# A decoder layer on one core: slot scores written on column halves, running sums by a scan, and the slot exponential bounded after it is taken

### Which function is being tuned?

```python
H, DK, M, CLAMP = 16, 128, 64, 32.0
q, k = _rope(hs @ Wq.T), _rope(hs @ Wk.T)            # per head, 256 x 128
s = jnp.clip(hs @ Ws1.T @ Ws2.T + bs2, -CLAMP, CLAMP)  # per head, 256 x 64 slots
z = jax.lax.cumlogsumexp(s, axis=2)                  # over the tokens
es, enz = jnp.exp(s), jnp.exp(-z)
A = jnp.where(mask, jnp.einsum('bhtd,bhjd->bhtj', q, k) * DK ** -0.5, 0.0)
ok = enz * jnp.einsum('bhtj,bhjm->bhtm', A, es)      # slot scores
qv = jax.nn.softmax(ok, axis=-1)
W2 = jnp.where(mask, jnp.einsum('bhtm,bhjm->bhtj', qv * enz, es), 0.0)
o = jnp.einsum('bhtj,bhjd->bhtd', W2, v)
o_g = o * lax.rsqrt(mean(o * o) + EPS) * g_norm_weight * (g * sigmoid(g))
x = _layernorm(x + o_g.reshape(B, T, H * DK) @ Wo.T)
```

### What was edited?

- Slot scores: es becomes the stationary operand, the causal scores move, and each head writes its own half of PSUM's partitions (64 columns of the array), so the result stands with the slots on the partitions. Two transposes turn it back for the softmax, and the probabilities are multiplied by the inverse sums after they are turned.
- Sums of es: a VectorE scan along the tokens in place of four matmuls and a split of es.
- Slot exponential: ScalarE reads PSUM directly, and GpSimd bounds the result between exp(-32) and exp(32); VectorE clips nothing.
- Softmax: VectorE takes the negated maximum, and ScalarE's exponential subtracts it as a bias and sums, in four instructions.
- GpSimd takes the sine product of q and the low part of the next key weights over from VectorE. The orders of all engines' steps change, and the slots use the PSUM bank of q.

```diff
 def slot_scores(u, b):                       # TensorE
-    for h in range(2):
-        m = slice(h * M, (h + 1) * M)
-        pe.matmul(ps_p[:, h * M:(h + 1) * M], at[:, h, 0:P], es[:, b % 2, m], start=True, stop=True)
-        pe.matmul(ps_p[:, (2 + h) * M:(3 + h) * M], at[:, h, P:T], es[:, b % 2, m], start=True, stop=False)
-        mm = pe.matmul(ps_p[:, (2 + h) * M:(3 + h) * M], at[:, h, T:T + P], es[:, b % 2, P + h * M:P + (h + 1) * M], start=False, stop=True)
+    pe.wait_ge(po_es, u + 1)
+    heads = [slice(h * M, (h + 1) * M) for h in range(2)]
+    for h, m in enumerate(heads):
+        pe.matmul(ps_p[m, 0:T], es[:, b % 2, m], at[:, h, 0:T], start=True, stop=False)
+    for h, m in enumerate(heads):
+        mm = pe.matmul(ps_p[m, P:T], es[:, b % 2, P + h * M:P + (h + 1) * M], at[:, h, T:T + P], start=False, stop=True)
+def turn_scores(u):
+    pe.wait_ge(ve_ok, u + 1)
+    for tt in range(TT):
+        mm = pe.transpose(ps_ok[:, tt * P:(tt + 1) * P], okT[:, tt * P:(tt + 1) * P], ident)
-def slot_sums_high(n): ...
-def slot_sums_low(n): ...
 # TensorE, a step that is neither the first nor the last
 scores(u)
-project_qk(u + 1, np_, nb)
+project_q(u + 1, np_, nb)
 slot_scores(u, b)
-turn_outputs(u - 1)
+project_k(u + 1, np_, nb)
+turn_scores(u)
 slots(u + 1, np_, nb)
-project_vg(u + 1, np_, nb)
-turn_probs(u)
-project_out(u - 1, ..., [0])
-slot_sums_high(u + 1)
+project_vg(u + 1, np_, nb, 0)
+turn_outputs(u - 1)
+project_vg(u + 1, np_, nb, 1, range(0, 1))
+turn_probs(u)
+project_vg(u + 1, np_, nb, 1, range(1, KT))
 token_weights(u, b)
-slot_sums_low(u + 1)
-project_out(u - 1, ..., [1])
+project_out(u - 1, ...)
 outputs(u, b)
 # ScalarE
-act.activation(es[:, b % 2, :], sc[:, :], ACT.Exp)
-copy(esh[:, :], es[:, b % 2, 0:T])
-act.activation(ee[:, :], okm[:, :], ACT.Exp, scale=float(DK) ** -0.5)
-copy(qeT[:, :], ps_qet)
+act.activation(raw_es[:, :], ps_s, ACT.Exp)
+for g in range(4):
+    act.activation(ee[:, g // 2, m], ps_ok[:, g * M:(g + 1) * M], ACT.Exp, bias=nmx[:, g:g + 1], accum_out=sume[:, g:g + 1])
+# order: exp_scores(u), swap_k(u + 1), exp_slots(u + 1), outputs_turned(u - 1), values and gate_tanh of u + 1
 # VectorE
-ve.tensor_tensor(heads(qsin), heads(swq), sin2, ALU.mult)
-ve.tensor_scalar(sc[:, :], ps_s, CLAMP, -CLAMP, ALU.min, ALU.max)
-ve.tensor_tensor(esl[:, :], es[:, b % 2, 0:T], esh[:, :].bitcast(F32), ALU.subtract)
-ve.tensor_reduce(sume[:, :], groups(ee[:, :]), AX, ALU.add)
-ve.reciprocal(enz[:, :], ps_c)
-low_k(p + 1)
+ve.tensor_tensor_scan(cum[:, :], e, e, 0.0, ALU.add, ALU.bypass)      # e = es[:, b % 2, T:2 * T]
+ve.reciprocal(enzT[:, :], cum[:, :])
+ve.scalar_tensor_tensor(out=okT, in0=ps_p, scalar=DK ** -0.5, in1=enzT, op0=ALU.mult, op1=ALU.mult)
+ve.tensor_reduce(nmx[:, :], groups(ps_ok), AX, ALU.max, negate=True)
+ve.tensor_tensor(qeT[:, :], ps_qet, enzT[:, :], ALU.mult)
 # GpSimd
-po.tensor_tensor(okm, ok, mx, ALU.subtract)
-po.tensor_tensor(qe, ee, enz, ALU.mult)
+def clip(n, b):
+    po.wait_ge(ac_es, n + 1)
+    after(po, pe_w2, 2 * (n - 1))
+    po.sem_inc(po_raw, 1)
+    po.tensor_scalar(es[:, b % 2, :], raw_es[:, :], ES_HIGH, ES_LOW, ALU.min, ALU.max)
 inverse_root(u - 1)
+rotate_q(u + 1)          # now with the sine product of q
+clip(u + 1, (b + 1) % B)
+rotate_k(u + 1)
 low_wo(p)                # b == 1
 low_q(p + 1)             # b == 2
+low_k(p + 1)
+low_vg(p + 1)
-rotate(u + 1)
```

More of the change, by code:

```diff
@@ L27 @@
+import math
 import numpy as np
@@ L51 @@
 CLAMP = 32.0
+ES_LOW, ES_HIGH = math.exp(-CLAMP), math.exp(CLAMP)
 EPS = 1e-5
@@ L105, in decoder_layer @@
         gate = sb("gate", [P, 2, TT, 2 * DK])
-        sc = sb("sc", [P, 2 * T])
+        raw_es = sb("raw_es", [P, 2 * T])
         es = sb("es", [P, 2, 2 * T])
[L109 to L112, removed]
+        cum = sb("cum", [P, T])
+        enzT = sb("enzT", [P, T])
         at = sb("at", [P, 2, 384])
         wt = sb("wt", [P, 2, 384])
[L115 to L118, removed]
+        okT = sb("okT", [P, T])
+        ee = sb("ee", [P, TT, P])
         qeT = sb("qeT", [P, T])
-        mx = sb("mx", [P, 4])
+        nmx = sb("nmx", [P, 4])
         sume = sb("sume", [P, 4])
@@ L183, in decoder_layer @@
         s1_cp, s1_last = sem("s1_cp"), sem("s1_last")
[L184 to L193, removed]
+        pe_q, pe_k, pe_s, pe_vg, pe_a, pe_p, pe_okt, pe_qet, pe_w2, pe_o, pe_ogt, pe_wo = (
+            sem("pe_" + n) for n in ("q", "k", "s", "vg", "a", "p", "okt", "qet", "w2", "o", "ogt", "wo"))
+        ac_swq, ac_swk, ac_at, ac_ogh, ac_es, ac_exp, ac_val, ac_th, ac_sq = (
+            sem("ac_" + n) for n in ("swq", "swk", "at", "ogh", "es", "exp", "val", "th", "sq"))
+        ve_ss, ve_zs, ve_ze, ve_at, ve_og, ve_qcos, ve_kcos, ve_ok, ve_mx, ve_qet, ve_ogl, ve_cum = (
+            sem("ve_" + n) for n in ("ss", "zs", "ze", "at", "og", "qcos", "kcos", "ok", "mx", "qet", "ogl", "cum"))
+        ve_gate, ve_enz, ve_wt, ve_acc = (sem("ve_" + n) for n in ("gate", "enz", "wt", "acc"))
+        po_rstd, po_raw, po_es, po_qsin, po_ksin, po_qr, po_kr = (
+            sem("po_" + n) for n in ("rstd", "raw", "es", "qsin", "ksin", "qr", "kr"))
         ld_tail, ld_w2 = sem("ld_tail"), sem("ld_w2")
@@ L309, in passes, with project, project_q @@
                     return mm
-                def project_qk(n, p, b):
-                    after(pe, ve_qcos, n)
-                    after(pe, ac_swq, n)
+                def project(o, n, b, m):
+                    cols, f = slice(b * T, (b + 1) * T), slice(m * P, (m + 1) * P)
+                    return passes(o[:, (m % 2) * T:(m % 2 + 1) * T], [(wh[:, k, f], wl[:, k, f], xh[:, k, cols], xl[:, k, cols]) for k in range(KT)])
+                def project_q(n, p, b):
+                    after(pe, ac_es, n)
                     after(pe, ve_acc, n - 2)
@@ L317, in project_qk @@
                         pe.wait_ge(w_q, p + 1)
[L318 to L339, removed]
-                    if b == 0:
[L341 to L344, removed]
+                    project(ps_q, n, b, 0)
@@ new lines, in project_q, with project_k, project_vg @@
+                    project(ps_q, n, b, 1).then_inc(pe_q, 1)
+                def project_k(n, p, b):
+                    after(pe, ve_kcos, n)
+                    after(pe, ac_swk, n)
+                    if b == 0:
+                        pe.wait_ge(w_k, p + 1)
+                    project(ps_k, n, b, 2)
+                    project(ps_k, n, b, 3).then_inc(pe_k, 1)
+                def project_vg(n, p, b, tt, ks=range(KT)):
+                    if tt == 0 and ks[0] == 0:
+                        after(pe, ac_val, TT * n)
+                        after(pe, ac_th, TT * n)
+                        after(pe, ve_gate, TT * n)
+                        after(pe, ve_og, n - 1)
+                        after(pe, ac_sq, n - 1)
+                        if b == 0:
+                            pe.wait_ge(w_vg, p + 1)
+                    t = slice((b * TT + tt) * P, (b * TT + tt + 1) * P)
+                    mm = passes(ps_vg[:, tt, :], [(xh[:, k, t], xl[:, k, t], wh[:, k, W_VG], wl[:, k, W_VG]) for k in ks],
+                                first=(ks[0] == 0), last=(ks[-1] == KT - 1))
+                    if ks[-1] == KT - 1:
+                        mm.then_inc(pe_vg, 1)
@@ L346, in slots @@
                 def slots(n, p, b):
-                    after(pe, ve_sc, n)
+                    pe.wait_ge(ve_qcos, n + 1)
+                    pe.wait_ge(ac_swq, n + 1)
                     if b == 0:
@@ L408, in outputs @@
                     if not is_last(u):
[L409 to L411 removed]
+                        pe.wait_ge(ac_val, TT * (u + 1) + 1)
+                        pe.wait_ge(ac_th, TT * (u + 1) + 1)
+                        pe.wait_ge(ve_gate, TT * (u + 1) + 1)
                     for h in range(2):
@@ L456, in _ @@
                 pe.wait_ge(x_ok, 1)
-                project_qk(0, 0, 0)
+                project_q(0, 0, 0)
+                project_k(0, 0, 0)
                 pe.wait_ge(ws1_ok, 1)
@@ L463, in _ @@
                 pe.matmul(ps[:, 7, 0:B], ones[0:1, :], mval[:, :], start=True, stop=True).then_inc(pe_valid, 1)
-                project_vg(0, 0, 0)
+                for tt in range(TT):
+                    project_vg(0, 0, 0, tt)
                 pe.wait_ge(s1_ok, 2)
@@ L492, in memory_scores @@
                     if b == 0 and tt == 0:
-                        pe.wait_ge(ve_enz, UNITS)
+                        pe.wait_ge(ve_kcos, UNITS)
+                        pe.wait_ge(ac_swk, UNITS)
                         pe.wait_ge(mask_ok, 1)
@@ L574, in step @@
                     slot_scores(u, b)
-                    if not is_first(u):
+                    if is_last(u):
                         turn_outputs(u - 1)
+                    else:
+                        project_k(u + 1, np_, nb)
+                    turn_scores(u)
                     if is_last(u):
                         memory_scores(0, 1)
+                        turn_probs(u)
```

(172 more changed lines are left out.)

94 lines of the change are left out of this document (23 added, 71 removed).

### Where does the old version spend its time?

How to read it: one execution, slowest core, us unless ns; L and a number is a source line. 1 busy time by engine, 2 the same in 40 slices (tenths; PEclk the granted TensorE clock), 3 DMA queues, 4 the chain that set the end, 5 groups by cost and what they waited for, 6 DMA issues and landing times. The chain is left out here.

```text
span 566.2 us, 11567 instructions
## 1 busy us (share of the span) xinstructions
PE 531.8 (94%) x3804; PEld 483.4 (85%) x3804; DVE 497.9 (88%) x1024; ACT 298.2 (53%) x653; POOL 281.3 (50%) x241
## 2 busy tenths in 40 slices
PE   5889899989998999899989998999899979999995
PEld 4779799989998999899989998999899967779795
DVE  4889999999999999999999999999999998868675
ACT  5556545655664566456645664566456534445542
POOL 1465645564556455646565566456646555212011
PEclk9999999999999999999999999999999989999998
DMA  8091200020002000200020002000000010000001
GB/s 289 31 396 66 79 3 8 10 79 0 13 6 79 0 19 0 79 0 19 0 79 0 19 0 79 0 19 0 0 0 2 1 43 33 1 1 20 20 1 38
DMA packets 5559, 21.63 MB, mean 38 GB/s; under 512 B 546, under 2 KB 1826, under 8 KB 4003
## 3 DMA queue, kind: packets, MB, share of 16 engines
q1 hardware_dynamic: 5538, 21.38, 10.4%
HBM read 20.33 MB, written 1.05 MB: 38 GB/s over the span
## 5 line engine op out<-in xcount | busy, mean ns | idle before, releaser
L643 ACT ACTIVATE rot<-ps 64x512 f32<-64x512 f32 x128 | 75.9, 593 | 78.3 <-PE ps L308 42.2
L308 PE MATMUL ps<-xh,wh 128*128 128x256 f32 x256 | 76.0, 297 | 10.0 <-DVE wl L956 6.8
L1254 POOL TENSOR_TENSOR rstd<-ze,con 128x4 f32<-128x4 f32 x32 | 32.6, 1019 | 83.8 <-DVE ze L931 83.8
L308 PE MATMUL ps<-xl,wh 128*128 128x256 f32 x256 | 73.4, 287 | 0.0
L308 PE MATMUL ps<-xh,wl 128*128 128x256 f32 x256 | 73.3, 286 | 0.0
L1290 POOL TENSOR_TENSOR okm<-ok,mx 128x256 f32<-128x256 f32 x32 | 19.7, 616 | 80.4 <-DVE mx L1144 80.4
L308 PEld LDWEIGHTS ps<-xh,wh 128*128 128x128 f32 x256 | 49.8, 195 | 11.3 <-issue 11.2
L681 ACT ACTIVATE sq<-ps 128x512 f32<-128x512 f32 x32 | 19.0, 595 | 74.3 <-PE ps L418 74.3
L1242 POOL TENSOR_TENSOR rot<-rot,con 128x512 f32<-128x512 f32 x32 | 54.9, 1715 | 3.6 <-ACT rot L643 3.6
L918 DVE RECIPROCAL enz<-ps 128x256 f32<-128x256 f32 x32 | 55.7, 1741 | 0.0
L308 PE MATMUL ps<-wh,xl 128*128 128x512 f32 x128 | 50.5, 395 | 0.0
(11 more groups left out here) (163 smaller groups left out, 1683.0 us busy)
## 6 DMA issues: line engine op xcount, KB each, us to landing
wraw<-w_pairs SPq DMA_DIRECT2D x7, 1088.0 KB, 4.9
woraw<-wo_pairs SPq DMA_DIRECT2D x8, 256.0 KB, 2.6
ctxf<-ctx_feat SPq DMA_DIRECT2D x1, 2048.0 KB, 7.8
ctxt<-ctx_tok SPq DMA_DIRECT2D x1, 2048.0 KB, 12.3
acc<-x_tok SPq DMA_DIRECT2D x1, 1024.0 KB, 9.0
w1raw<-w SPq DMA_DIRECT2D x1, 1024.0 KB, 13.3
rot<-w SPq DMA_DIRECT2D x1, 1024.0 KB, 4.7
ctxf<-x_feat SPq DMA_DIRECT2D x1, 768.0 KB, 7.3
```

The source lines that it names most:

```text
L308: mm = pe.matmul(o, a, b, start=first and n == 0, stop=last and n == len(ops) - 1)
L643: return act.activation(o, i, ACT.Copy)
L1254: po.tensor_tensor(rstd[:, :], ze[:, :], con[:, C_HALF:C_HALF + 4], ALU.pow).then_inc(po_rstd, 1)
```

### How fast was the old version?

| | |
|---|---|
| time, median of 3 runs (lowest to highest) | 571.07 us (567.96 to 572.9) |
| the profiled execution's span | 566.2 us |
| TensorE, matmul busy | 531.8 us, 94% |
| VectorE busy | 497.9 us, 88% |
| ScalarE busy | 298.2 us, 53% |
| GpSimd busy | 281.3 us, 50% |
| granted TensorE clock, mean | 0.993 |

### What did the forecast say?

TensorE was taken to bound three units of four almost alone. Taking 0.6 us off 31 units and 0.7 more off 8 fourths gives 24 us, less about 3 for added waits: 550 us, 531 to 569 in eight cases of ten.

### What happened to the run time?

Change in run time: +11.5%.

| | before | after |
|---|---|---|
| time, median | 569.52 us | 634.96 us (633.98 to 637.12) |
| ratio, 95% interval | | 1.1152, 1.1104 to 1.1201: slower |
| span of the profiled execution | 566.2 us | 632.3 us |
| TensorE / VectorE busy | 531.8 / 497.9 us | 541.2 / 446.4 us |
| ScalarE / GpSimd busy | 298.2 / 281.3 us | 302.4 / 295.7 us |

The time before is here the median of four runs. VectorE lost 51 us of work and the kernel still became 65 us slower. From the first output matmuls to the last, the loop took 438.9 us before and 501.4 us after; the part ahead of it grew by 3.7 us and the part behind it not at all. So the loop is where to look.

What follows compares the result with a forecast made beforehand.

Steps and rivals of the forecast that it cites:

- about 1 us: At the pair change, three weight splits on GpSimd precede the next unit's work and should delay that unit by about 1 us.
- TensorE loses 0.4 to 0.9 us a unit, and that lies on the path: Main loop: cheaper slot scores and dropped sums, less two transposes, net 0.4 to 0.9 us per unit off TensorE's path.
- 0.55 for the sums: TensorE in each unit: both halves of the slot sums take about 0.55 us, and they go.
- VectorE falls well behind TensorE: Main loop: VectorE loses more work than it gains, and most of the fourth unit's 1.8 us goes with it.
- The other side that was named: Serial GpSimd chain, bounding 2.5 us, delays rotated keys and scores, 0.3 us net per unit: 580 us; slower given 0.11.
- almost no slack: GpSimd in each unit: rotated keys come only some 4 us after the exponential, which has almost no slack.

### Why was the prediction wrong?

The forecast was 550 us, 3.7% faster; the kernel took 634.96 us against 569.52, ratio 1.1152.

- **Main cause: the low part of the output weights came too late, 36.4 of the 65.4 us.** The loop has 32 units, one sequence and one pair of heads each, four for each pair of weights. In the second of each four the change puts that GpSimd subtraction (each weight less its high part, a "split") behind the rotation and the bounding for the next unit, while TensorE's output projection in the same step waits for it. TensorE stood still for 4.0 us in one unit of each four and then ran at 1.2 GHz (granted clock 0.50). With this one position put back the time was 598.55 us; the kernel before with this one position changed took 631.95 in a single run. The prediction listed what was added to GpSimd and put "about 1 us" on each fourth unit for three weight splits; the fourth split, which only changed its place, it did not follow to its reader. That is the step that failed first.
- **The step "TensorE loses 0.4 to 0.9 us a unit, and that lies on the path".** The saving is there: the slot scores fell from 1.28 to 0.80 us (both heads' 256 columns in 0.48 us), the sums' matmuls went, two transposes cost 0.14 us where they start back to back: about 0.9 us a unit, with the prediction's 0.55 for the sums. But it did not count, because TensorE stopped being the bound. Ordinary units rose from 13.59 to 14.5 us, and TensorE waited in each, 0.89 us for the causal weights and 0.34 us for the low part of the outputs in the unit shown; in the three ordinary units of a group before it had no such wait.
- **What bounds a unit instead: a serial loop over three engines.** In the ordinary unit shown it runs through the maximum (VectorE), four exponentials, key swap, slot exponential and high part of the outputs (ScalarE), low part of the outputs, scan, gates and causal weights (VectorE), and then, without a further wait, through TensorE's outputs, scores, projections and slot scores to the turn that the next maximum reads: 7.5 us from the maximum's start at 271.28 to TensorE's at 278.77, and 7.0 from there to the next maximum at 285.78. The bounding on GpSimd is not in it, by 0.3 us: it had ended when VectorE came to the scan. With the output weights back in place, shortening the loop at either of the two places tried shortened the unit: one exponential for four, with three groups' maxima and sums left out, took 0.7 us off an ordinary unit (574.67 us); with the sums over the tokens left out, a copy for the scan took 0.4 (587.28), and a copy of one column took 1.1 to 1.2 (562.99), less than the scan's 1.51. Moving the scan behind the causal weights on VectorE took nothing (600.63): TensorE then waited 0.86 us ahead of the next projection.
- **The step "VectorE falls well behind TensorE".** True by busy time, 71% against 88% before, and useless: its idle time lies where it waits for the loop's other engines (2.06 us ahead of the turned probabilities and 0.61 ahead of the low part of the outputs in the unit shown), while its own instructions in the loop stand one behind the other.
- **The scan had no price in the prediction, and it was lengthened by a neighbour.** Alone it takes 0.68 us; in the loop it took 1.51, since it follows the same bounding as GpSimd's sine product of the keys, starts while that runs, and ends half a microsecond after it. With GpSimd held back until the scan was over it took 0.68 in every unit, and 12.1 us came back, 586.45. More did not come, because in ordinary units the keys were then 0.27 us late, and the unit with GpSimd's splits and the one behind it gained only 0.3 us together, where two ordinary ones gained 1.1. The Trainium skill, in "SBUF — State Buffer", section "Who interferes with whom", says that a VectorE instruction with two SBUF inputs contends with a GpSimd one that reads SBUF, and that the contention is for a shared pair of ports, which is an exclusive lock. The trace agrees that they contend, 0.68 us with GpSimd held back and 1.51 us beside its product, and nearly with a lock: the scan ended 0.54 us after the product, a little less than the 0.68 it takes alone.
- **The other side that was named, a bounding of 2.5 us on GpSimd that delays the rotated keys, did not occur:** it takes 0.61 us, and the sine products 1.28 where they had been 1.72. The "almost no slack" of the keys was 1.6 us in the unit shown: they were done at 278.60, and the scores began at 280.19.
- **About 1 us at the pair change**, the unit in which GpSimd makes three splits of the next pair's weights, was the right size (15.44 us against 14.41 for the unit after it). That GpSimd's splits cause it is not shown: the power behind them waited for VectorE and not for the splits, 0.35 us, and TensorE waited 0.50 us in that unit for an addition of VectorE. So the size may be luck.

With hardly any scan and with the output weights in place the rest of the change would have been a gain of about 1%, 562.99 us, ratio 0.988; that kernel leaves the sums out. With the computation complete, the best that was run stood at 586.45 us. What the last 16 us over the kernel before (570.51 us beside that run) are made of was not taken apart further, and stays open. Two parts of the loop that still stand in it were priced: the four exponentials, 23.9 us in the run that made them one, and what is left of the scan, 23.5 us from 586.45 to 562.99.

### What carries over to other kernels?

When a change reorders an in-order engine, follow each instruction that only moved to whoever waits for it: a 1.3 us subtraction that had sat in idle time cost 36 us once it stood behind others. Taking work from the busiest engine pays only until the chain of waits around it is the longer one, so add up the loop from one unit's result to the next unit's same result, over all engines. Two instructions that one event releases on VectorE and GpSimd need not run side by side for free: here the scan, and a copy in its place, each took about 0.8 us longer beside GpSimd's product.

### What did the runs show of the hardware?

- A VectorE scan of 128x256 fp32 took 0.68 us with GpSimd held back, and 1.51 us beside a GpSimd product over two SBUF inputs; a VectorE copy of the same size took 0.29 us with GpSimd idle and 1.12 us beside the product.
- A pause of 4.0 us on TensorE was followed by some 5 us at half the clock in the unit shown, in which the projection and outputs took 5.24 us, against 3.07 without the wait in an ordinary unit; that is a second price of the same wait.
- Two fp32 products of 64 stationary columns each, written to different halves of the partitions, took 0.48 us together for 256 columns. The Trainium skill, "TensorE: Matmul & The Clock Gate", Part 3, says that matmuls on different column groups run at the same time; the trace agrees, since one such product with all 128 columns takes 0.43 us (280.19 to 280.62, the attention scores of the kernel after).
- Each of ScalarE's exponentials with a sum brought a read of the accumulator of 0.2 us with it; four of 64 columns took 1.32 us up to the next instruction, where one of 256 took 0.60.
